# Graph attention with a layer norm on 8 cores: the shift of the norm moves from GpSimd to VectorE, the flag read moves behind the finish

### What is the reference?

```python
def gnn(relation, context, adj, W_common, w_left, b_left, w_right, b_right):
    in_fts = context @ W_common.T                    # context (8192, 512), W_common (256, 512)
    left, right = in_fts @ w_left + b_left, in_fts @ w_right + b_right
    logits = left[:, None] + right[None, :]
    logits = jnp.where(logits >= 0, logits, 0.2 * logits)
    logits = jnp.where(adj <= 0.0, -jnp.inf, logits) # adj (8192, 8192)
    return relu(softmax(logits, axis=-1) @ relation)

def layernorm(x, eps=1e-5):
    m, v = mean(x, -1), var(x, -1)
    return (x - m) / sqrt(v + eps)

out = layernorm(x + gnn(x, ...))                     # x (8192, 256), f32
```

### Which lines change?

GpSimd's part for a group shrinks from four operations (variance + eps, power, -mean, product) to two. The shift becomes one VectorE instruction, (mean * -1) * root, which waits for GpSimd's power; it is placed two groups behind the reciprocal in VectorE's order, and the order of the last groups' reciprocals, moments and shifts is written out. The flag is read by VectorE and ScalarE behind their finish, and by SyncE behind the issue of the eight stores. GpSimd and TensorE read it where they did.

```diff
--- before.py
+++ after.py
@@ -190,7 +190,6 @@
         s_mv = sem("mean_and_variance_ready")
         s_ve = sem("variance_eps_ready")
         s_rstd = sem("rstd_ready")
-        s_neg = sem("mean_negated")
         s_nmr = sem("shift_ready")
         s_out = sem("rows_normalised")
         s_last = sem("last_rows_normalised")
@@ -271,10 +270,10 @@
                 if c + 1 < NCH:
                     load_context(c + 1)
                     load_x(c + 1)
+            for g in range(G):
+                store(g)
             sp.wait_ge(s_flag, 1)
             general = sp.value_load(flag)
-            for g in range(G):
-                store(g)
             sp.wait_ge(s_store, 16 * G)
             with sp.If(general != 0):
                 sp.wait_ge(s_grp, G)
@@ -319,12 +318,6 @@
                 nc.gpsimd.tensor_scalar(sg[:, 9:10], sg[:, 8:9], EPS, None, ALU.add).then_inc(s_ve, 1)
                 pool.wait_ge(s_ve, n + 1)
                 nc.gpsimd.tensor_tensor(sg[:, 10:11], sg[:, 9:10], power, ALU.pow).then_inc(s_rstd, 1)
-                turn, g = divmod(n, G)
-                if g < G - 1:
-                    nc.gpsimd.tensor_scalar(sg[:, 12:13], sg[:, 7:8], -1.0, None, ALU.mult).then_inc(s_neg, 1)
-                    pool.wait_ge(s_rstd, n + 1)
-                    pool.wait_ge(s_neg, turn * (G - 1) + g + 1)
-                    nc.gpsimd.tensor_tensor(sg[:, 11:12], sg[:, 12:13], sg[:, 10:11], ALU.mult).then_inc(s_nmr, 1)
 
 
             n = 0
@@ -585,9 +578,9 @@
                     keep(PPC * c)
                 high(c)
                 keep(PPC * c + 1)
+            finish(0)
             act.wait_ge(s_flag, 1)
             general = act.value_load(flag)
-            finish(0)
             with act.If(general != 0):
                 act.wait_ge(g_step, 6)
                 act.wait_ge(g_xmax, NCH)
@@ -806,21 +799,31 @@
                 nc.vector.bn_aggr(sg[:, 7:9], sg[:, 1:7]).then_inc(s_mv, 1)
 
 
+            def shift(n):
+                sg = st[:, n % G, :]
+                dve.wait_ge(s_rstd, n + 1)
+                nc.vector.scalar_tensor_tensor(out=sg[:, 11:12], in0=sg[:, 7:8], scalar=-1.0, in1=sg[:, 10:11],
+                                               op0=ALU.mult, op1=ALU.mult).then_inc(s_nmr, 1)
+
             def finish(first, unscale=None):
-                for g in range(G):
-                    if g == G - 1:
+                for g in range(G - 1):
+                    reciprocal(first + g)
+                    if g >= 1:
                         moments(first + g - 1, unscale)
-                    reciprocal(first + g)
-                    if 1 <= g < G - 1:
-                        moments(first + g - 1, unscale)
+                    if g >= 2:
+                        shift(first + g - 2)
+                moments(first + G - 2, unscale)
+                reciprocal(first + G - 1)
+                shift(first + G - 3)
                 moments(first + G - 1, unscale)
+                shift(first + G - 2)
                 dve.wait_ge(s_rstd, first + G)
                 nc.vector.tensor_scalar(y[:, G - 1, :], y[:, G - 1, :], st[:, G - 1, 7:8], st[:, G - 1, 10:11],
                                         ALU.subtract, ALU.mult).then_inc(s_last, 1)
 
+            finish(0)
             dve.wait_ge(s_flag, 1)
             general = dve.value_load(flag)
-            finish(0)
             with dve.If(general != 0):
 
                 pens = [0]
```

### What does the profiler show before the change?

One profiled execution on the slowest core, in us unless ns is written; L12 is line 12 of the kernel. 1 busy time (PEld: TensorE's weight loads), 2 busy tenths in 40 slices (PEclk: granted clock), 3 DMA queues, 4 the chain that ended last, 5 costly groups with the idle time before them and its releaser, 6 DMA issues.

```text
span 219.3 us, 4363 instructions; the slowest of 8 cores (213.3 to 219.3 us)
## 1 busy us (share of the span) xinstructions
PE 189.6 (86%) x1583; PEld 156.8 (72%) x1583; DVE 188.3 (86%) x435; ACT 122.8 (56%) x216; POOL 65.8 (30%) x78
## 2 busy tenths in 40 slices
PE   5758589699999999999899999989997999849920
PEld 1314377578888888888788878778886888637810
DVE  2079899999999999897999988999799989997760
ACT  2037488293756665739383928383749365821441
POOL 2002707440404040503232322323050506030773
PEclk9996999969999999999999999999999999996996
DMA  5799999999999999999999999999999997000122
GB/s 59 229 303 326 347 326 326 332 332 346 337 335 336 335 338 332 321 315 324 353 338 337 331 326 341 346 337 329 323 340 332 308 319 280 18 0 0 51 76 76
DMA packets 10953, 60.63 MB, mean 276 GB/s; under 512 B 1584, under 2 KB 2608, under 8 KB 4784
## 3 DMA queue, kind: packets, MB, share of 16 engines
q1 hardware_dynamic: 10928, 60.30, 83.2%
HBM read 59.25 MB, written 1.05 MB: 275 GB/s over the span
## 4 chain that ended last, share of the span: by engine, by line
DMA 52%; DVE 30%; issue 8%; POOL 5%; SPq 2%; ACT 1%; DVEq 0%; PE 0%; POOLq 0%
DMA context_ring<-in_ctx 44%; DVE adjacency_words L684 11%; DVE dot_products L622 10%; DMA adjacency_words<-in_adj 8%; DVE x_pairs L676 4%; POOL row_statistics L321 2%; DVE adjacency_words L714 1%; POOL row_statistics L324 1%; POOL row_statistics L319 1%; POOL row_statistics L327 1%; SPq L234 1%; ACT adjacency_words L507 0%; DVE left_and_biases L690 0%; SPq L238 0%; DVE column_words L664 0%
## 5 line engine op out<-in xcount | busy, mean ns | idle before, releaser
L390 PE MATMUL accumulators<-x_pairs,adjacency_words 128*128 128x257 f16 x512 | 119.6, 276 | 10.7 <-DVE adjacency_words L684 9.4
L391 PE MATMUL accumulators<-x_pairs,adjacency_words 128*128 128x257 f16 x512 | 119.7, 276 | 0.0
L684 DVE SCALAR_TENSOR_TENSOR adjacency_words<-row_words,column_words,adjacency_words 128x1024 f32<-128x1024 f32 x60 | 87.7, 1484 | 5.9 <-ACT adjacency_words L503 5.6
L394 PE MATMUL accumulators<-x_pairs,adjacency_words 128*128 128x257 f16 x512 | 73.2, 276 | 1.3 <-POOL x_pairs L343 1.3
L390 PEld LDWEIGHTS accumulators<-x_pairs,adjacency_words 128*128 128x128 f16 x512 | 50.6, 99 | 20.9 <-issue 14.4
L503 ACT ACTIVATE adjacency_words<-adjacency_words 128x2048 f32<-128x2048 f32 x30 | 57.1, 1903 | 12.2 <-DMA adjacency_words<-in_adj 12.2
L394 PEld LDWEIGHTS accumulators<-x_pairs,adjacency_words 128*128 128x128 f16 x512 | 50.6, 99 | 8.7 <-issue 1.8
L391 PEld LDWEIGHTS accumulators<-x_pairs,adjacency_words 128*128 128x128 f16 x512 | 50.6, 99 | 6.6
L622 DVE SCALAR_TENSOR_TENSOR dot_products<-context_ring,v_right 128x512 f32<-128x512 f32 x64 | 48.7, 811 | 2.6 <-DMA context_ring<-in_ctx 2.6
L340 POOL TENSOR_TENSOR x_scaled<-x_ring,x_factors_scaled 128x512 f32<-128x512 f32 x14 | 17.8, 1273 | 109.7 <-ACT x_pairs L521 109.7
L531 ACT ACTIVATE squares<-x_ring 128x512 f32<-128x512 f32 x28 | 17.4, 622 | 27.0 <-DMA x_ring<-in_x 27.0
(11 more groups left out here) (70 smaller groups left out, 96.2 us busy)
## 6 DMA issues: line engine op xcount, KB each, us to landing
adjacency_words<-in_adj SPq DMA_DIRECT2D x32, 1024.0 KB, 30.4
context_ring<-in_ctx SPq DMA_DIRECT2D x16, 1024.0 KB, 31.0
x_ring<-in_x SPq DMA_DIRECT2D x14, 512.0 KB, 30.5
own_x<-in_x SPq DMA_DIRECT2D x2, 512.0 KB, 15.9
out_rows<-rows_out SPq DMA_DIRECT2D x8, 128.0 KB, 2.0
w_common_rows<-in_w_common SPq DMA_DIRECT2D x1, 512.0 KB, 5.7
weight_vectors<-in_w_vectors SPq DMA_DIRECT2D x1, 2.0 KB, 2.1
biases<-in_b_both SPq DMA_DIRECT2D x1, 1.0 KB, 10.2
```

The lines of the kernel that those rows point to most:

```text
L390: nc.tensor.matmul(ps[:, g, 0:D + 1], hi, X[:, 0, 0:D + 1], start=first, stop=False)
L391: nc.tensor.matmul(ps[:, g, 0:D + 1], lo, X[:, 0, 0:D + 1], start=False, stop=False)
L394: return nc.tensor.matmul(ps[:, g, 0:D + 1], hi, X[:, 1, 0:D + 1], start=False, stop=last)
L684: nc.vector.scalar_tensor_tensor(out=w, in0=arow[:, :], scalar=t[:, jb:jb + 1], in1=w, op0=ALU.max, op1=ALU.min).then_inc(s_word, 1)
```

### How fast was the old version?

| | |
|---|---|
| median of 3 runs | 219.53 us (218.9 to 221.65) |
| profiled execution, slowest core (core 0) | span 219.3 us |
| spans of the 8 cores in it | 213.3 to 219.3 us |
| busy share of core 0: TensorE, VectorE, ScalarE, GpSimd | 86%, 86%, 56%, 30% |
| last matmul, last normalise, last store landed | 209.70, 216.55, about 219 us |

### What happened to the run time?

New time over old: 0.9869, so faster.

| | before | after |
|---|---|---|
| median | 219.61 us (218.9 to 221.65) | 216.8 us (216.24 to 218.36) |
| ratio, 95% interval | | 0.9869 (0.9822 to 0.9917) |
| profiled execution, slowest core | 219.3 us (core 0) | 215.2 us (core 6) |

The kernel became 1.3% faster. The slowest core is another one in each execution (flags were ready between 193.5 and 199.8 us over the cores before), so stretches are compared as medians over the eight cores of one execution. Each is a difference of two starts or ends on a core's timeline; the flag is the start of its last reduction (L782 before, L775 after). A store counts as landed at SyncE's branch behind the wait for it, some 0.02 us after its last piece.

A forecast was written before the change was run, and what follows sets the result against it. The prediction took the finish after the last mask words, paced by GpSimd, as the bound: 1.8 us saved before the last moments and 1.2 behind them, 3.0 us less, tail kept, giving 216.5 us, range 215.0 to 218.4.

The forecast's parts named there:

- GpSimd paced the finish: Finish after the last mask words: GpSimd's four operations took 1.87 us a group, against TensorE's 1.3; two would leave about 0.97.
- the length of the chain: Rival named with the experiments: four dependent operations ahead of ScalarE's normalise, quotients queueing behind, set the finish; no chance given.
- 3.0 us forecast: End of the finish: eps, power and last normalise start near 213.1 us instead of 216.14, 3.0 us less.
- 1.8 us ahead of the last moments: Before the last group's moments: seventh moments end at 210.2 us instead of 212.0, the last reciprocal following; 1.8 us saved.
- 1.2 behind them: After the last moments: GpSimd is free at once, where its last eps started 1.4 us late; 1.2 us saved.
- stores keep their tail, with the flag read hidden under the last store: Behind the last normalise: stores' tail unchanged; the slower case had SyncE's flag read lengthening it.
- The read ahead of the first reciprocal: Start of the finish: removing the 0.54 us flag read gives some 0.3 us, absorbed by later waits for TensorE.

### Why was the prediction right, and which of its steps missed?

**The main cause: GpSimd paced the finish, and no longer does.** The prediction said that four small operations a group kept GpSimd busy for 1.87 us a group while TensorE delivered one every 1.3 us, that two operations would leave 0.97 us, and that one more small instruction would still leave VectorE at TensorE's pace. After, the middle groups are 1.32 us apart on GpSimd, with a wait for VectorE ahead of all but one, and from the flag to the end of the last normalise it takes 13.37 us instead of 16.76. With the shift on VectorE and all flag reads put back it took 13.29 us; with the flag reads alone moved, 16.26 us and 1.0015 of the time; with GpSimd made to do its two old operations for nobody, 15.63 us and 0.9965 of the time. The last matmul ended 9.92 us behind the flag before and 9.94 after, so TensorE has no part in the gain.

So the relief of GpSimd makes it, and its occupation, not the length of the chain, is most of it: 2.26 of 3.39 us came back with work that nothing depended on. Of the other 1.13 us, 0.20 is the earlier start of GpSimd's first operation, and 0.91 is that GpSimd did the same four operations quicker there (11.77 us from the first group's to the last group's, against 12.68). This was the negations: seven of them took 1.61 us together instead of 2.75, as the old order of waits made most of them start together with VectorE's residual sum, where one took 0.49 us and ended 0.08 us behind the sum, against 0.23 us alone. By the Trainium skill, GPSIMD Engine Reference, section Specifications, GpSimd's interfaces to SBUF are shared with VectorE and contend with VectorE instructions that read two inputs from SBUF; the residual sum reads two, and the trace agrees with that.

**The size of the gain in the finish: 3.0 us forecast, 3.4 measured.** The forecast had 1.8 us ahead of the last moments and 1.2 behind them. Ahead, it put the last reciprocal 0.5 us behind the last matmul's end, where it had been 2.3 us behind; it came 0.20 us behind, so this was 2.1 us and not 1.8. The last moments then took 0.05 us longer, as another group's shift stands among them. Behind them it was 1.36 (2.93 to 1.57); the prediction's own figures, a wait of 2.35 us before and 1.0 after, give 1.35, and the 1.2 is what its total left over.

**The step that missed: "stores keep their tail, with the flag read hidden under the last store".** From the end of the last normalise to the end of the span (the tail) it took 3.75 us, not 2.78. This loss of 1.0 us stood against a finish that gained 0.4 us more than was forecast, and against what differs between executions; that the time came out at 216.8 us against 216.5 is in part luck.

The program ends once every engine has reported, and in all eight profiled cores of both kernels the last to report was VectorE, not SyncE with its store (by 0.13 to 1.01 us in the changed kernel; where it is as little as 0.13, the records don't exclude that one thing held both). The loss has two parts. First, VectorE's branch comes later: with its flag read behind the finish it is 0.18 us behind the end of the last normalise instead of 0.40 us ahead of it, 0.58 us. Second, from this branch to the end of the span it takes 3.58 us instead of 3.19, 0.39 us.

Two runs separate the parts. With the flag reads alone moved, the branch was as late (0.20 us behind) and the way to the end as short as before (3.22 us): the tail grew by 0.66 us, to 3.44, though the last store had landed in 2.04 us. With the shift on VectorE and all flag reads put back, the branch was as early as before, and the tail grew by 0.36 us, to 3.14. There the late store counted: in the four cores where it landed in 2.82 to 2.98 us SyncE reported last and the tail was 3.26 to 3.41 us, in the other four 2.78 to 3.01 us. In no profiled core of any kernel did the program end sooner than 3.07 us after VectorE's branch.

By the Trainium skill, Runtime: NRT & Kernel Launch, section Instruction fetch mechanics, a taken branch to code outside of the two pages held must wait until a DMA has brought the target page; the trace agrees so far that an 8 KB fetch starts 1.0 to 1.4 us behind VectorE's branch in the cores of the profiled executions, though the records don't say which engine a fetch is for. That fetch took 0.50 us before and 0.76 after and ended 1.54 and 1.84 us behind the branch, and VectorE reported 1.40 and 1.42 us behind its end: 0.30 of the 0.39 us had passed when the fetch ended.

Why it takes longer is inferred. The last store is slower too, 2.88 us from issue to landing instead of 2.18: the finish now ends 4.87 us behind TensorE's branch, where the second of two 16 KB code fetches falls, and no longer 8.37 us behind. A slow store goes with such a fetch (2.83 us in the median of 32 cores with it, 2.1 in 28 without, over all profiled executions). That the 16 KB fetch is what slows either is not shown, since the run that moved TensorE's branch cleared it from the store in only some cores.

**The read ahead of the first reciprocal.** It was forecast to give 0.3 us at the start and nothing at the end. The first moments came 0.46 us sooner, and put back the reads cost nothing at the end (13.29 against 13.37 us), as the later groups wait for TensorE. Moved alone, in the kernel where GpSimd paces, they gave 0.50 us in the finish and lost 0.66 us in the tail. In the changed kernel moving VectorE's read brings nothing in the finish and, by the traces, loses some 0.2 us in the tail (3.59 us against 3.36 with it put back); the times of these two kernels, 0.9847 and 0.984 of the kernel before, don't show this loss.

### What carries over to other kernels?

An engine that is busy for 30% of the span can still set the end: where one engine does a few tiny operations for each of several groups, compare its time for a group with the pace at which the groups arrive, and move what another engine does in 0.13 us. A step taken out of a pipeline's head is worth something only while the slowest stage stands behind it; what is moved to the tail instead can be paid there, as the branch 0.58 us later was here. Every engine's way to the end of the program counts, not only the last store's: ask which engine reports last. When a stretch is shortened, look at what its end will now collide with.

### What did the runs show of the hardware?

A GpSimd operation on 128x1 elements takes 0.19 to 0.24 us alone (the power 0.57). A negation took 0.49 us and a product 0.46 when they started together with a VectorE instruction of 128x256 with two inputs from SBUF, and they ended 0.05 to 0.08 us behind it. A store of 128 KB that was issued last landed 2.1 us after its issue in the median, and in 2.83 us where a 16 KB code fetch overlapped its start. From VectorE's taken branch over the general path to the end of the span it took at least 3.07 us, in 64 profiled cores, and the span ended 0.22 or 0.23 us behind the last engine that reported.
